# Expert shares spread over the partitions by transfers, and multiplied into the hidden tile in the second and third mixture

## The chip, the cores and the metric

The kernel runs on one core of a Trainium2 chip. The metric is the device time of one launch in microseconds. Before the change it is 2865.3 us, the median of three runs (2863.56 to 2876.27).

The core's engines run side by side and meet at semaphores: TensorE (PE) multiplies matrices and writes PSUM; VectorE (DVE) and ScalarE (ACT) work element by element on PSUM and SBUF; GpSimd (POOL) on SBUF alone; SyncE (SP) issues transfers (DMAs).

## The reference, cut to what matters

A four-layer transformer over x of 8 x 256 tokens of 128 numbers (2048 tokens). Each layer has an attention part and a feed-forward part. The feed-forward part of layers 1, 2 and 3 is a mixture of 8 experts with two experts chosen for each token. With xn the normalised token, s_e the share of expert e for that token (zero for the six that were not chosen), a mixture computes

```
y = sum over e of  down_e( silu(gate_e(xn)) * linear_e(xn) * s_e )
x = x + y
```

The kernel computes all eight experts for all tokens. The hidden width is 512 in the first mixture, 256 in the third and 128 in the second. Since linear_e is a matrix product without a bias, the share may be multiplied into its input, into its output, or into the product of both branches.

## The kernel before, in words

The program is a sequence of blocks; at the end of each block all engines meet, and a small block in which SP clears that block's semaphores follows. Attention (layers 0, 1, 3) and the local attention of layer 2 are not changed. Each mixture (`experts`) has two blocks.

The first (`route`) normalises x, splits it into a rounded part `x_high` and a rest `x_low`, scores the experts and finds the two best. The shares stand as 128 tokens x 8 experts; `pair` holds their rounded part and rest side by side, and TensorE transposes it (L1360) so that `shares` has 16 rows, one for each expert and part, and 2048 columns. ScalarE and VectorE each copy two of its four pieces out of PSUM.

The second block does the products. Its unit is a step v: one chunk of 128 hidden units of one expert e (`chunks` is 4, 1 and 2 in mixtures 1, 2 and 3), for a group of 512 tokens. There are 4 groups r, so 128, 32 and 64 steps. All products are in split precision: three matmuls of 512 columns each (`product`, L1468 to L1470). In a step the engines do, in this order of the code:

- TensorE: three matmuls for the gate branch `g_ps`, three for the linear branch `l_ps`, in the first chunk of an expert one more (`share`, L1476) for the expert two ahead, and three for the down product `y_ps` of the step three before (`DOWN_LAG`). The share matmul multiplies the 16 rows of `shares` by a selecting matrix so that all 128 partitions of `share_ps` hold expert e's shares.
- ScalarE: silu of the gate (L1558), the rounding of the scaled input `xc_high` once an expert (L1538), and of the previous step's hidden tile `hid_high` (L1544). In group 0 of mixtures 1 and 3, at the first chunk of an expert, it also rounds the weights of a later expert (`split_high`, L1406), for which it waits for their load.
- VectorE: `hid` = gated times linear (L1625), once an expert `xc` = xn times `share_ps` (L1607), and `hid_low` of the previous step (L1611).
- GpSimd: `xc_low` once an expert (L1584), and in group 0 the rest of the weights `w_low` (L1410).

The linear branch reads `xc_high` and `xc_low`, so it waits for the chain share matmul, xc, xc_high, xc_low, which runs two experts ahead. Two buffers of each PSUM tile let TensorE run at most two steps ahead of silu and of `hid`. SP loads the selecting matrix (L1458) and then the weights of the experts that `route` has not loaded (6, 0 and 4 in the three mixtures), with two staging buffers in mixture 1 and four in mixture 3.

## Time and profile before

| | |
|---|---|
| median of three runs | 2865.3 us |
| the profiled execution's own time | 2862.82 us |
| its span, first to last instruction | 2861.0 us |
| TensorE busy | 2572.0 us, 90% |
| VectorE busy | 2230.0 us, 78% |
| ScalarE busy | 1981.8 us, 69% |
| GpSimd busy | 674.9 us, 24% |
| mean granted TensorE clock | 0.915 |

The three blocks of products last, from SP's first transfer in them to SP's first transfer behind them, 302.07, 106.04 and 164.98 us. The rest of the span is attention, the quantised feed-forward part and the routing blocks. Busy shares are averages over stages with different limits, so a change in one stage is read in that stage. Clock 1.00 is 2.4 GHz and 0.50 is 1.2 GHz. Times of matmuls overlap: the start of one to the start of the next tells what a matmul costs, not its duration.

### The profile page before, as it was taken

The numbers are of one execution on the slowest core, as the hardware profiler recorded it, in microseconds if no ns is written. First come the engines' busy times: TensorE is split into PE (matmuls) and PEld (weight loads), VectorE is DVE, ScalarE is ACT, GpSimd is POOL, SyncE is SP. The second block draws the span as 40 slices with busy tenths as digits, with TensorE's granted clock in tenths as the row PEclk, the third lists the DMA queues.
The fourth block names the chain that finished last, engine by engine and source line by source line (L and its number), as shares of the span: only waits on it lengthen the run. The fifth ranks groups of instructions, "written<-read, shape, count | busy, mean of one in ns | idle before, by whom it ended". The sixth has DMA issues, their size and how long they took to land. (4 is left out here: it accounts for less than half of the span.)

```text
span 2861.0 us, 59346 instructions
## 1 busy us (share of the span) xinstructions
PE 2572.0 (90%) x22335; PEld 1437.1 (50%) x22338; DVE 2230.0 (78%) x3236; ACT 1981.8 (69%) x4002; POOL 674.9 (24%) x621
## 2 busy tenths in 40 slices
PE   5999999995599999999779996587999999998598
PEld 2455445442344544444457774455454444443376
DVE  6888888884788888888477776567888888884687
ACT  3888888884388888888655553444688888876455
POOL 3222222220412222222041112134322222210321
PEclk7999999996599999999789997778899999997699
DMA  6334443320222222222020000002222222210100
GB/s 151 95 92 105 105 105 92 95 70 8 78 82 93 83 81 94 93 82 82 23 67 1 1 1 20 23 1 77 72 80 93 93 82 91 83 49 6 42 1 15
DMA packets 44254, 186.52 MB, mean 65 GB/s; under 512 B 8204, under 2 KB 15116, under 8 KB 43972
## 3 DMA queue, kind: packets, MB, share of 16 engines
q1 hardware_dynamic: 43400, 181.71, 20.9%
q8 instruction: 177, 2.90, 0.4%
q0 software_dynamic: 512, 1.05, 0.1%
q14 instruction: 105, 0.86, 0.1%
q10 hardware_dynamic: 60, 0.00, 0.0%
HBM read 116.11 MB, written 66.63 MB: 64 GB/s over the span
## 5 line engine op out<-in xcount | busy, mean ns | idle before, releaser
L574 DVE TENSOR_REDUCE L_partmax<-L_guard 128x2 f32<-128x804 f32 x1536 | 1471.4, 994 | 233.7 <-PE L_guard L715 208.1
L870 ACT ACTIVATE L_probs<-L_score 128x512 f32<-128x512 f32 (+1 forms) x2688 | 1365.1, 566 | 351.1 <-PE L_score L730 339.5
L748 PE MATMUL L_o_ps<-L_probs,L_vx 128*32 128x256 f32 (+1 forms) x9984 | 819.4, 401 | 3.2 <-issue 3.1
L730 PE MATMUL L_score<-L_qs,L_kst 32*128 32x256 f32 (+1 forms) x4992 | 749.9, 335 | 3.0 <-ACT L_probs L870 2.6
L715 PE MATMUL L_guard<-L_kst,L_qg 32*128 32x402 f32 x3072 | 701.9, 455 | 32.5 <-DVE L_partmax L574 13.4
L730 PEld LDWEIGHTS L_score<-L_qs,L_kst 32*128 32x128 f32 (+1 forms) x4992 | 465.8, 183 | 460.9 <-ACT L_probs L870 212.2
L715 PEld LDWEIGHTS L_guard<-L_kst,L_qg 32*128 32x128 f32 x3072 | 291.8, 187 | 173.2 <-issue 92.0
L748 PEld LDWEIGHTS L_o_ps<-L_probs,L_vx 128*32 128x32 f32 (+1 forms) x9984 | 200.1, 109 | 203.6 <-issue 97.7
L935 POOL CAST L_tqh<-L_tq 128x256 fp32r<-128x256 f32 x96 | 38.1, 396 | 1032.7 <-ACT L_tq L848 1032.2
L1558 ACT ACTIVATE e_gated<-e_g_ps 128x512 f32<-128x512 f32 x224 | 134.1, 599 | 203.5 <-PE e_g_ps L1470 202.6
L1625 DVE TENSOR_TENSOR e_hid<-e_gated,e_l_ps 128x512 f32<-128x512 f32 x224 | 154.1, 688 | 111.9 <-PE e_l_ps L1470 101.9
L1611 DVE TENSOR_TENSOR e_hid_low<-e_hid,e_hid_high 128x512 fp32r<-128x512 f32 x224 | 217.9, 973 | 13.4 <-ACT e_hid_high L1544 13.0
L1584 POOL TENSOR_TENSOR e_xc_low<-e_xc,e_xc_high 128x512 fp32r<-128x512 f32 x96 | 126.1, 1314 | 371.7 <-ACT e_xc_high L1538 371.0
L922 POOL TENSOR_TENSOR L_vx<-L_vc,L_bv 128x416 f32<-128x416 f32 x96 | 101.5, 1068 | 233.1 <-PE L_o_ps L748 172.9
L1544 ACT ACTIVATE e_hid_high<-e_hid 128x512 fp32r<-128x512 f32 x224 | 139.5, 623 | 11.2 <-DVE e_hid L1625 11.2
L669 PE MATMUL L_score<-L_wv,L_ctxT 128*128 128x128 f32 (+1 forms) x624 | 96.1, 297 | 21.9 <-DMA L_bo<-in_L_xcond_bo 21.9
L1410 POOL TENSOR_TENSOR e_w_low<-e_w_stage,e_w_high 128x1536 fp32r<-128x1536 f32 (+2 forms) x24 | 54.2, 2259 | 258.9 <-ACT e_w_high L1406 258.1
L666 PE MATMUL L_score<-L_ctxT,L_wk 128*128 128x512 f32 x192 | 97.0, 592 | 11.2 <-DMA L_ctxT<-in_ctxT 11.2
L669 PEld LDWEIGHTS L_score<-L_wv,L_ctxT 128*128 128x128 f32 (+1 forms) x624 | 78.4, 196 | 48.2 <-DMA L_bo<-in_L_xcond_bo 22.4
L1468 PE MATMUL e_y_ps<-e_hid_high,e_w_high 128*128 128x512 f32 x224 | 97.7, 436 | 4.5 <-DVE e_hid_low L1611 4.2
L599 DVE RECIPROCAL L_rcp<-L_guard 128x8 f32<-128x8 f32 x96 | 19.9, 208 | 96.8 <-PE L_guard L695 96.8
L1468 PE MATMUL e_l_ps<-e_xc_high,e_w_high 128*128 128x512 f32 x224 | 91.7, 410 | 2.7 <-POOL e_xc_low L1584 2.7
(282 smaller groups left out, 2829.6 us busy)
## 6 DMA issues: line engine op xcount, KB each, us to landing
L_kst<-key_stacks SPq DMA_DIRECT2D x96, 800.5 KB, 4.4
key_stacks<-L_khigh SPq DMA_DIRECT2D x46, 800.5 KB, 6.8
L_ctxT<-in_ctxT SPq DMA_DIRECT2D x26, 800.5 KB, 4.4
key_stacks<-L_klow SPq DMA_DIRECT2D x23, 800.5 KB, 7.6
e_w_stage<-in_L_experts SPq DMA_DIRECT2D x8, 768.0 KB, 4.5
key_stacks<-ones_line SPq DMA_DIRECT2D x48, 100.1 KB, 4.9
e_w_stage<-in_L_experts SPq DMA_DIRECT2D x8, 384.0 KB, 4.9
e_w_stage<-in_L_experts SPq DMA_DIRECT2D x8, 192.0 KB, 3.8
```

The lines of the kernel that those rows point to most:

```text
L574: nc.vector.tensor_reduce(partmax[:, q, 2 * half:2 * half + 2, run], bank(n)[:, :].rearrange("p (a w) -> p a w", a=2)[:, :, 0:RUN], axis=A ...
L669: last = nc.tensor.matmul(ps[0:chunk_rows(chunk), i * P:(i + 1) * P], ctxT[:, keys(chunk)], wv[:, :], start=True, stop=True)
L715: last = nc.tensor.matmul(ps[:, 512 * a:512 * a + RUN], qg[s % 2][rows, q * P:(q + 1) * P], kst[g][rows, RUNS[run]:RUNS[run] + RUN], start ...
L730: done = nc.tensor.matmul(ps[0:chunk_rows(c), (c - 2 * i) * S:(c - 2 * i + 1) * S], kst[s % G][rows, keys(c)], qs[s % 2][rows, :], start=T ...
L748: last = nc.tensor.matmul(o_ps[32 * j:32 * j + 32, 0:S], vx[0:rows, g * J + j, c, :], probs[place][0:rows, c % 2, :], start=c == 0, stop=c ...
L870: nc.scalar.activation(probs[unit % PROBS][0:rows, :, :].rearrange("p c q -> p (c q)")[:, 0:wide], score_ps[n % SBANKS][0:rows, 0:wide], A ...
L1468: nc.tensor.matmul(out, w[0], x[0], start=start, stop=False)
L1544: nc.scalar.activation(hid_high[v % BUFS][:, :], hid[v % 2][:, :], ACT.Copy).then_inc(hid_high_ready, 1)
L1558: nc.scalar.activation(gated[v % 2][:, :], g_ps[v % 2][:, :], ACT.Silu).then_inc(silu_done, 1)
L1584: nc.gpsimd.tensor_tensor(xc_low[e % BUFS][:, :], xc[e % 2][:, :], xc_high[e % BUFS][:, :].bitcast(F32), ALU.subtract).then_inc(xc_low_rea ...
L1611: nc.vector.tensor_tensor(hid_low[v % BUFS][:, :], hid[v % 2][:, :], hid_high[v % BUFS][:, :].bitcast(F32), ALU.subtract).then_inc(hid_low ...
L1625: nc.vector.tensor_tensor(hid[v % 2][:, :], gated[v % 2][:, :], l_ps[v % 2][:, :], ALU.mult).then_inc(hid_ready, 1)
```

## The change

The rounding into `pair` is gone; the shares themselves are transposed to 8 rows in plain float32. SP writes each of the four pieces to a tensor in memory (`expert_shares`) as soon as it is copied out of PSUM, and does not wait for it in that block. In the block of products SP waits for the four writes and then reads row e of the group's shares into all 128 partitions of `spread[e]`, a transfer of 256 KB, for all eight experts of group 0, ahead of the remaining weight loads. For a later group, the transfer for expert e waits until expert e of the group before has used its buffer. The share matmuls, the selecting matrix and its rounding are gone.

Mixture 1 keeps the scaled input: `xc` = xn times `spread[e]`, now with both operands in SBUF. Mixtures 2 and 3 (`by_hidden`) have no xc, xc_high and xc_low: both branches read `x_high` and `x_low`, VectorE computes `raw` = gated times linear and then `hid` = raw times `spread[e]`, with the previous step's `hid_low` between the two. GpSimd has work there only for the weights of group 0. The semaphores of the window transfers of layer 2 and of the output move to the outer level and are no longer cleared.

```diff
 MIXTURES = {
+    1: dict(chunks=4, gated=0, linear=512, down=1024, early=2, by_hidden=False),
+    2: dict(chunks=1, gated=0, linear=128, down=256, early=E, by_hidden=True),
+    3: dict(chunks=2, gated=256, linear=0, down=512, early=4, by_hidden=True),
...
             sp.wait_ge(loaded, 32)
+            for i in range(4):
+                sp.wait_ge((shares_by_scalar, shares_by_vector)[i % 2], i // 2 + 1)
+                sp.dma_start(m["shares"][layer - 1, :, i * 512:(i + 1) * 512], shares[:, i * 512:(i + 1) * 512]).then_inc(m["shares_out"][i], 16)
...
-            done(nc.vector.tensor_copy(pair[:, :, 0:E], share[:, :, :]))
-            done(nc.vector.tensor_tensor(pair[:, :, E:2 * E], share[:, :, :], pair[:, :, 0:E].bitcast(F32), ALU.subtract))
...
-                    last = nc.tensor.transpose(t_ps[i][0:2 * E, k * P:(k + 1) * P], pair[:, 4 * i + k, :].bitcast(F32), m["ident"][:, :])
+                    last = nc.tensor.transpose(t_ps[i][0:E, k * P:(k + 1) * P], share[:, 4 * i + k, :], m["ident"][:, :])
...
-            sp.dma_start(select[:, :, :], t["select"]).then_inc(select_in, 16)
-            load(sp, early, E, w_in, w_low_ready)
+            for r in range(GROUPS):
+                sp.wait_ge(m["shares_out"][r], 16 * layer)
+            for r in range(GROUPS):
+                for e in range(E):
+                    f = r * E + e
+                    if r > 0 and by_hidden:
+                        sp.wait_ge(hid_ready, (f - E + 1) * NC)
+                    elif r > 0:
+                        sp.wait_ge(xc_ready, f - E + 1)
+                    sp.dma_start(spread[e][:, :], m["shares"][layer - 1, e:e + 1, r * W:(r + 1) * W].to_broadcast([P, W])).then_inc(spread_in[e], 16)
+                if r == 0:
+                    load(sp, early, E, w_in, w_low_ready)
...
-            pe.wait_ge(select_ready, 1)
...
-                    if c == 0:
+                    if c == 0 and not by_hidden:
                         pe.wait_ge(xc_low_ready, r * E + e + 1)
-                    if not (first and v < 2):
+                    if by_hidden and not (first and v < 2):
+                        pe.wait_ge(raw_ready, n - 1)
+                    elif not (first and v < 2):
                         pe.wait_ge(hid_ready, n - 1)
...
-                    if c == 0 and not (last and e + AHEAD >= E):
-                        share(r, e + AHEAD)
...
+                    if by_hidden:
+                        if not (first and v < 2):
+                            dve.wait_ge(hid_ready, n - 1)
+                        nc.vector.tensor_tensor(raw[v % 2][:, :], gated[v % 2][:, :], l_ps[v % 2][:, :], ALU.mult).then_inc(raw_ready, 1)
+                        if not (first and v == 0):
+                            hidden_low((v - 1) % V, n - 1)
+                        dve.wait_ge(raw_ready, n + 1)
+                        if c == 0:
+                            dve.wait_ge(spread_in[e], 16 * r + 16)
+                        if not (first and v < 2):
+                            dve.wait_ge(hid_low_ready, n - 1)
+                        nc.vector.tensor_tensor(hid[v % 2][:, :], raw[v % 2][:, :], spread[e][:, :], ALU.mult).then_inc(hid_ready, 1)
```

On TensorE, in mixture 2, one step with its neighbours. Names: `e_g_ps`, `e_l_ps` and `e_y_ps` are the gate, linear and down results.

```order
L1470 MATMUL e_l_ps<-e_xc_high,e_w_low 128x512
L1476 MATMUL e_share_ps<-e_shares,e_select_rounded 128x512
L1468 MATMUL e_y_ps<-e_hid_high,e_w_high 128x512
L1469 MATMUL e_y_ps<-e_hid_low,e_w_high 128x512
L1470 MATMUL e_y_ps<-e_hid_high,e_w_low 128x512
```

The same place after the change, in which the down product follows the linear branch directly and the linear branch reads the unscaled input.

```order
L1489 MATMUL e_l_ps<-e_x_high,e_w_high 128x512
L1490 MATMUL e_l_ps<-e_x_low,e_w_high 128x512
L1491 MATMUL e_l_ps<-e_x_high,e_w_low 128x512
L1489 MATMUL e_y_ps<-e_hid_high,e_w_high 128x512
L1490 MATMUL e_y_ps<-e_hid_low,e_w_high 128x512
L1491 MATMUL e_y_ps<-e_hid_high,e_w_low 128x512
```

On VectorE, in the looped groups of mixture 2, two steps before the change.

```order
L1625 TENSOR_TENSOR e_hid<-e_gated,e_l_ps 128x512
L1604 REGISTER_ALU
L1607 TENSOR_TENSOR e_xc<-xnT,e_share_ps 128x512
L1611 TENSOR_TENSOR e_hid_low<-e_hid,e_hid_high 128x512
L1621 REGISTER_ALU
L1625 TENSOR_TENSOR e_hid<-e_gated,e_l_ps 128x512
```

And after it, still three operations a step, of which now two read both operands from SBUF, and with the rest of the previous step between the two multiplications of this one.

```order
L1644 TENSOR_TENSOR e_raw<-e_gated,e_l_ps 128x512
L1629 TENSOR_TENSOR e_hid_low<-e_hid,e_hid_high 128x512
L1652 TENSOR_TENSOR e_hid<-e_raw,e_spread 128x512
L1639 REGISTER_ALU
L1644 TENSOR_TENSOR e_raw<-e_gated,e_l_ps 128x512
```

On SP, from the end of the routing block of mixture 1 into its block of products, before. The ISA rows are the semaphore clears.

```order
L281 ISA x20
L277 UNCONDITIONAL_BRANCH
L1456 UNCONDITIONAL_BRANCH
L1458 DMA e_select<-in_select 16x1024
L1400 DMA e_w_stage<-in_L_experts 128x1536 x6
```

After the change, four writes stand in the routing block, two more clears, and eight spreading transfers ahead of the six weight loads.

```order
L1261 DMA expert_shares<-r_shares 8x512 x4
L1222 UNCONDITIONAL_BRANCH
L282 UNCONDITIONAL_BRANCH
L285 ISA x22
L281 UNCONDITIONAL_BRANCH
L1468 UNCONDITIONAL_BRANCH
L1479 DMA e_spread<-expert_shares 128x512 x8
L1405 DMA e_w_stage<-in_L_experts 128x1536 x6
L1479 DMA e_spread<-expert_shares 128x512 x24
```

## Rows read from the trace of the kernel before

**Rows 1.** Engine busy time by stretch: the three blocks of products, start:end, length, each engine.
```profile
1443.18:1745.25 302.07, 290.61 (x1200) 223.40 (x1200) 222.82 (x293) 173.00 (x299) 64.20 (x38) 0.98 0.05 17
1871.47:1977.51 106.04, 98.24 (x336) 60.64 (x336) 73.16 (x101) 56.34 (x101) 41.34 (x33) 0.90 0.01 1
2690.58:2855.56 164.98, 157.86 (x624) 115.14 (x624) 129.08 (x165) 95.05 (x169) 48.94 (x36) 0.96 0.03 11
```

**Rows 2.** Instructions in order of time, TensorE, mixture 3: start, us, engine, line, out<-in.
```profile
2760.31 0.39 PE L1470 MATMUL e_l_ps<-e_xc_high,e_w_low 128*128 128x512 f32 x1
2760.63 0.50 PE L1476 MATMUL e_share_ps<-e_shares,e_select_rounded 16*128 16x512 f32 x1
...
2763.01 0.39 PE L1470 MATMUL e_l_ps<-e_xc_high,e_w_low 128*128 128x512 f32 x1
...
2765.05 0.39 PE L1470 MATMUL e_l_ps<-e_xc_high,e_w_low 128*128 128x512 f32 x1
```

**Rows 3.** Instructions in order of time, TensorE and its weight loads, mixture 2.
```profile
1922.80 0.39 PE L1468 MATMUL e_g_ps<-e_x_high,e_w_high 128*128 128x512 f32 x1
...
1923.39 0.19 PEld L1468 LDWEIGHTS e_l_ps<-e_xc_high,e_w_high 128*128 128x128 f32 x1 [0.17 <-POOL e_xc_low L1584]
...
1925.50 0.40 PE L1468 MATMUL e_g_ps<-e_x_high,e_w_high 128*128 128x512 f32 x1
```

**Rows 4.** Instructions in order of time, VectorE without a wait between them, mixture 2.
```profile
1962.10 0.68 DVE L1607 TENSOR_TENSOR e_xc<-xnT,e_share_ps 128x512 f32<-128x512 f32 x1
...
1962.70 0.69 DVE L1611 TENSOR_TENSOR e_hid_low<-e_hid,e_hid_high 128x512 fp32r<-128x512 f32 x1
```

**Rows 5.** Instructions in order of time, group 0 of mixture 1, where weights are split.
```profile
1479.23 0.39 PE L1468 MATMUL e_g_ps<-e_x_high,e_w_high 128*128 128x512 f32 x1
...
1482.22 3.51 POOL L1410 TENSOR_TENSOR e_w_low<-e_w_stage,e_w_high 128x1536 fp32r<-128x1536 f32 x1 [4.75 <-ACT e_w_high L1406]
...
1482.63 3.64 DVE L1611 TENSOR_TENSOR e_hid_low<-e_hid,e_hid_high 128x512 fp32r<-128x512 f32 x1 [0.35 <-ACT e_hid_high L1544]
...
1486.33 0.50 PE L1468 MATMUL e_y_ps<-e_hid_high,e_w_high 128*128 128x512 f32 x1 [0.85 <-DVE e_hid_low L1611]
```

**Rows 6.** Instructions in order of time, start of mixture 2: last share copy, first product.
```profile
1868.82 0.68 DVE L1321 CAST e_shares<-r_t_ps 16x512 fp32r<-16x512 f32 x1 [0.96 <-PE r_t_ps L1360]
...
1875.34 0.80 PE L1468 MATMUL e_g_ps<-e_x_high,e_w_high 128*128 128x512 f32 x1
```

**Rows 7.** Granted clock (after the five busy times), first product to full clock, mixtures 2, 3.
```profile
1875.34:1894.32 18.98, 18.20 (x43) 10.75 (x43) 9.22 (x15) 9.65 (x16) 6.91 (x6) 0.59 0.00 1
2694.48:2704.46 9.98, 9.19 (x21) 5.67 (x20) 4.30 (x7) 6.49 (x10) 5.65 (x4) 0.56 0.24 93
```

**Rows 8.** Instructions in order of time, weight loads and first split, mixture 3.
```profile
2690.97 1.83 SPq L1400 DMA_DIRECT2D e_w_stage<-in_L_experts  x4
...
2697.92 0.84 ACT L1406 ACTIVATE e_w_high<-e_w_stage 128x768 fp32r<-128x768 f32 x1
...
2698.91 1.83 POOL L1410 TENSOR_TENSOR e_w_low<-e_w_stage,e_w_high 128x768 fp32r<-128x768 f32 x1 [0.70 <-ACT e_w_high L1406]
```

**Rows 9.** Transfers: KB each, us to landing, 1745:1870; GB/s in 1.5 us slices, 1440:1500.
```profile
w_number<-in_numbers SPq DMA_DIRECT2D x1, 128.0 KB, 2.9
w_wc<-in_L_WcT SPq DMA_DIRECT2D x1, 128.0 KB, 2.8
...
GB/s 5 0 44 201 418 406 25 0 0 0 0 217 307 11 0 0 0 53 229 242 0 0 0 0 86 352 86 0 0 0 0 168 352 4 11 0 0 0 0 0
```

**Rows 10.** Instructions in order of time, end of mixture 2.
```profile
1969.41 0.39 PE L1470 MATMUL e_l_ps<-e_xc_high,e_w_low 128*128 128x512 f32 x1
...
1969.89 0.69 DVE L1625 TENSOR_TENSOR e_hid<-e_gated,e_l_ps 128x512 f32<-128x512 f32 x1 [0.56 <-PE e_l_ps L1470]
...
1970.50 1.48 DVE L1611 TENSOR_TENSOR e_hid_low<-e_hid,e_hid_high 128x512 fp32r<-128x512 f32 x2
1970.62 0.63 ACT L1544 ACTIVATE e_hid_high<-e_hid 128x512 fp32r<-128x512 f32 x1 [0.98 <-DVE e_hid L1625]
```

More of the change, by code:

```diff
@@ L200, in build @@
         m["rows_out"] = sem("rows_out")
+        m["window_in"] = [sem(f"window_in{b}") for b in range(B)]
+        m["stored"] = sem("out_stored")
+        m["shares"] = nc.dram_tensor("expert_shares", (3, E, TOK), F32, kind="Internal").ap()
+        m["shares_out"] = [sem(f"shares_out{i}") for i in range(TOK // EXPERT_TOK)]
         for layer in (0, 1, 3):
@@ L215, in build @@
         experts(nc, t, m, 3)
-        finish(nc, m, out, sem)
+        finish(nc, m, out)
 class Setup:
@@ L1203, with route @@
 MIXTURES = {
-    1: dict(chunks=4, gated=0, linear=512, down=1024, early=2),
-    2: dict(chunks=1, gated=0, linear=128, down=256, early=E),
-    3: dict(chunks=2, gated=256, linear=0, down=512, early=4),
+    1: dict(chunks=4, gated=0, linear=512, down=1024, early=2, by_hidden=False),
+    2: dict(chunks=1, gated=0, linear=128, down=256, early=E, by_hidden=True),
+    3: dict(chunks=2, gated=256, linear=0, down=512, early=4, by_hidden=True),
 }
-def route(nc, t, m, layer, shares, x_high, x_low, early, stages, load, split_high, split_low):
+def route(nc, t, m, layer, x_high, x_low, early, stages, load, split_high, split_low):
     tag = f"r{layer}"
@@ L1226, in sem @@
             return sems[-1]
+        shares = sb("shares", [E, TOK])
         gate = sb("gate", [P, E])
@@ L1416, in experts @@
         early = shape["early"]
-        route(nc, t, m, layer, shares, x_high, x_low, early, STAGES, load, split_high, split_low)
+        route(nc, t, m, layer, x_high, x_low, early, STAGES, load, split_high, split_low)
         sems = []
@@ L1426, in psum @@
             return ctx.enter_context(nc.psum_tensor(f"{tag}_{name}", [P, W], F32))
-        select, select_rounded = sb("select", [2 * E, E, P]), sb("select_rounded", [2 * E, E, P], F32R)
-        xc = [sb(f"xc{i}", [P, W]) for i in range(2)]
-        xc_high, xc_low = ([sb(f"xc_{part}{i}", [P, W], F32R) for i in range(BUFS)] for part in ("high", "low"))
+        by_hidden = shape["by_hidden"]
+        spread = [sb(f"spread{e}", [P, W]) for e in range(E)]
+        if by_hidden:
+            raw = [sb(f"raw{i}", [P, W]) for i in range(2)]
+            raw_ready = sem("raw_ready")
+        else:
+            xc = [sb(f"xc{i}", [P, W]) for i in range(2)]
+            xc_high, xc_low = ([sb(f"xc_{part}{i}", [P, W], F32R) for i in range(BUFS)] for part in ("high", "low"))
+            raw_ready = None
         gated = [sb(f"gated{i}", [P, W]) for i in range(2)]
@@ L1470, in product @@
                 return nc.tensor.matmul(out, w[1], x[0], start=False, stop=stop)
-            def share(r, e):
-                if not (isinstance(r, int) and r == 0 and e < 2):
-                    pe.wait_ge(xc_ready, r * E + e - 1)
-                nc.tensor.matmul(share_ps[e % 2][:, :], select_rounded[:, e % E, :], shares[:, tokens(r, e)], start=True, stop=True).then_inc(share_ready, 1)
             def product_down(v, n):
@@ L1518, in group @@
                         turn(r - 1, isinstance(r, int) and r == 1)
-            for e in range(AHEAD):
-                share(0, e)
             group(0, True, False)
@@ L1555, in group @@
                     act.wait_ge(gate_ready, n + 1)
-                    if not (first and v < 2):
+                    if by_hidden and not (first and v < 2):
+                        act.wait_ge(raw_ready, n - 1)
+                    elif not (first and v < 2):
                         act.wait_ge(hid_ready, n - 1)
@@ L1561, in group @@
                     e = (v - 1) // NC + AHEAD
-                    if (v - 1) % NC == 0 and not (first and v == 0) and not (last and e >= E):
+                    if not by_hidden and (v - 1) % NC == 0 and not (first and v == 0) and not (last and e >= E):
                         input_high(r, e)
@@ L1567, in group @@
                         take_y(r - 1, isinstance(r, int) and r == 1)
-            for e in range(AHEAD):
+            for e in range(0 if by_hidden else AHEAD):
                 input_high(0, e)
@@ L1592, in group @@
                         pool.wait_ge(w_low_ready, e + 1)
-                    if not (last and e + AHEAD >= E):
+                    if not by_hidden and not (last and e + AHEAD >= E):
                         input_low(r, e + AHEAD)
-            for e in range(AHEAD):
+            for e in range(0 if by_hidden else AHEAD):
                 input_low(0, e)
-            groups(pool, group)
+            if by_hidden:
+                group(0, True, False)
+            else:
+                groups(pool, group)
         @block.vector
@@ L1706, in local_attention @@
         place_in = sem("place_in")
-        window_in = [sem(f"window_in{b}") for b in range(B)]
+        window_in = m["window_in"]
         valid_ready, below_ready = sem("valid_ready"), sem("below_ready")
```

49 lines of the change are left out of this document (25 added, 24 removed).

## The prediction, made before the changed kernel was run

> **What bounds the kernel now.** I read the page first: TensorE is busy 90% of the span, but the change touches only the three blocks of products, so I asked for the busy times of just these stretches [rows 1]. TensorE is busy 290.61 of 302.07 us, 98.24 of 106.04 and 157.86 of 164.98; VectorE comes second with 74, 69 and 78%. Then I read each block in order of time, for what one step costs and which engine waits where.
>
> In mixture 3 [rows 2] the last linear matmul of a step starts at 2763.01 and that of the next at 2765.05: nine matmuls in 2.04 us, 0.227 us each. The step ahead, with the share matmul in it, takes 2.70 us. So a share matmul costs TensorE 0.65 us, nearly three ordinary matmuls, whatever its duration says. In mixture 2 every step has one, and a step takes 1925.50 - 1922.80 = 2.70 us, of which some tenths are also a wait for the last link of the scaled input's chain on GpSimd [rows 3]. TensorE sets the pace in all three blocks, and the share matmuls are on it.
>
> There are two places where it does not. In group 0 of mixture 1 GpSimd computes weight rests of 3.51 us. VectorE's `hid_low`, both operands in SBUF, starts beside one and lasts 3.64 us [rows 5] where it otherwise takes 0.69 [rows 4]: it stands still until GpSimd is done. TensorE then waits 0.85 us for it. And at the start of each block TensorE waits for the chain from the selecting matrix: SP's first transfer is at 1871.47 [rows 1], the first gate matmul at 1875.34 [rows 6].
>
> On that standstill: the Trainium skill (SBUF — State Buffer, section "SBUF: two separate sides") has VectorE and GpSimd hold the pair exclusively, and VectorE needs it with two SBUF inputs; by that rule, the trace agrees (3.64 us beside 3.51). It speaks against this change in one respect: xc and the new `hid` get a second SBUF operand and can now be blocked. It would cost something in group 0 alone, which I price below from rows.
>
> **The change part by part.** Share matmuls, mixture 1: 32, of which two stand in the start and six beside the weight splits of group 0. For these six, the trace shows a chain that holds TensorE: gate matmul of the first chunk at 1479.23, silu, weight rounding, weight rest 1482.22, `hid_low` until 1486.27, down product at 1486.33 [rows 5]: 7.10 us in which TensorE has 24 matmuls (5.45 us) and the share matmul. Without the share matmul the chain is as long, and TensorE waits 0.65 us more. So they gain nothing. The other 24 gain 24 x 0.65 = 15.6 us. The start: before, select transfer, rounding, share matmul, xc; after, write, spread, xc. A transfer of half the size that repeats one row over all partitions landed in 2.9 us [rows 9], close to the 3.87 us from SP's first transfer to the first product; I take even, within 1.5 us. The first weights for group 0 come later, behind 2 MB of shares, and their split holds ScalarE; at half clock two steps of TensorE cover it. Bounds for mixture 1: 11 to 17 us.
>
> Mixture 2, rebuilt from its start, since both branches need nothing but x: the first product can stand where SP's first transfer stood, 3.9 us earlier. The clock granted is 0.59 over the 18.98 us from the first product on, so TensorE was at 1.2 GHz for 18.98 x 2 x 0.41 = 15.6 us; in mixture 3 for 9.98 x 2 x 0.44 = 8.8 us [rows 7]. I take 11.5, between the two, and keep both ends. In it go 11.5 / 0.455 = 25 matmuls. To the last linear matmul there are 276, so 251 follow at 0.227: 57.1 us. I allow 1.8 us for the transposes between groups. From that matmul to the block's end it was 1977.51 - 1969.41 = 8.1 us [rows 1, 10]; now `raw` and the delayed `hid_low` come ahead of the last `hid`, 2 x 0.60 [rows 4], so 9.3. Sum 79.7 us against 106.04: 26.3 us less. With 15.6 us at the lower clock 2.0 less gain, with 8.8 us 1.4 more.
>
> Does VectorE keep up? It has three operations a step, at 0.60 us from start to start when nothing is waited for [rows 4], and one addition a group: 1.88 us of TensorE's 2.05. The narrower limit is a loop: `hid` 1969.89, `hid_high` on ScalarE 1970.62, `hid_low` (the second of the 1.48 us pair) 1971.30 [rows 10], then the next `hid` 0.60 later: 2.01 us, since in the new order, shown with the change, `hid` stands behind `hid_low`. 2.01 is under 2.05 by 0.04. The loop just fits; TensorE may run two steps ahead of `raw`, less the linear branch's own 0.7 us and `raw`'s 0.69: some 2.7 us. I take no loss; the other end is under the rivals. The spread transfers of later groups have seven steps, 14 us, to land; eight of them are 2 MB in 16.4 us, 128 GB/s where 418 GB/s were reached [rows 9].
>
> On the same transfer, the Trainium skill (DMA: Bandwidth & Descriptors, section "Anatomy of one DMA") gives 2.0 us and the bytes at 436 GB/s; an estimate from that page is 2.6 us for one spread. No run here has yet shown a spread; the sum above does not use it.
>
> Mixture 3: the start has a new obstacle. ScalarE splits expert 4's weights straight behind silu of step 0 and waits for their load. SP issued four loads in 1.83 us, 0.46 each [rows 8]; eight spreads put the first load 3.7 us back, and 2 MB plus its own 384 KB at 418 to 300 GB/s need 6 to 8 us beside a latency of 2: it lands 8 to 10 us after the block's start; I take 8.5, plus 0.84 for the split and silu of step 1: TensorE starts step 3 at 10.0, not at its unhindered 18 x 0.455 = 8.2. The other 546 matmuls up to the last linear one: 124.0 us. The clock is low for 1.5 us more: 0.8. Transposes 1.8, end 9.3 as in mixture 2. In group 0 four weight rests of 1.83 us block `hid_low` and now `hid`: up to 7.3 us of VectorE, against that 2.7 us of lead and what the half clock hides; I take 1.5 us of waiting, bounds 0 and 5. Sum 147.4 us against 164.98: 17.6 us less, bounds 12 and 21.
>
> Small things. Two VectorE operations a mixture go; SP's fourth write (0.46) comes. Nothing net, within 1 us. Semaphore clears: 20, 26 and 22 at the ends become 25, 32 and 28, the routing blocks add 2 each, local attention drops 8: 15 more. The 1.97 us from the last share copy's end, 1869.50, to 1871.47 [rows 1, 6] hold 26 clears, so one costs under 0.08; I take 0.8 us in all.
>
> Sum: 15.6 + 26.3 + 17.6 - 0.8 = 58.7 us. The profiled execution took 2862.8 us, so 2804.1; the median of the runs is 2.5 us above it, which I leave in the range.
>
> **The rivals.** (a) VectorE and ScalarE's loop becomes the bound in mixtures 2 and 3. For: only 0.04 us are free, two operations more read SBUF twice, and a semaphore wait on the instruction just ahead would add about 0.2. Against: `raw`, which `hid` waits for, stands two instructions ahead. With 0.2 more a step takes 2.21, over 96 steps 0.16 x 96 = 15 us: 2819.
>
> (b) The start of mixture 3 loses its gain: the load lands at 10 us or later, TensorE stands 3 us or more, and the clock has to rise anew (8.8 us at half speed cost 4.4 of work). For: loads behind 2 MB. Against: TensorE has run 8 us by then. With it about 6 us go: 2810.
>
> (c) Slower than before: the spreads are slow, since 128 partitions read one row of memory. At T us each, mixture 2's group takes 8T once that is over 16.4 us, mixture 3's once over 33. It eats the gain from T = 4.0 us on (mixture 2 then takes 128 us for 66, a loss of 62); at T = 5.2 mixture 2 loses 100 and mixture 3 loses 35, against 59: 2880. For: no such stream is in the trace. Against: 128 KB that repeat one row took 2.9 us, 128 KB without repeat 2.8 [rows 9].
>
> (d) The share matmuls do not shorten mixture 1 at all, because the wait moves to `hid_low` there too: 2820. Against: outside group 0 TensorE stands at nine matmuls in 2.04 us without a wait.
>
> **How the numbers follow.** Forecast 0.62, (a) 0.18, (b) 0.12, (c) 0.03, (d) 0.05. The likeliest case gives 2804. Its own bounds are 2795 (all ends good: 17 + 28 + 21 = 66, and 2 us for the small things) and 2816 (11 + 24 + 12). To reach 8 in 10 I take (b) in and most of (a): 2793 to 2820. About 0.5%, 14 us, is what a measurement can tell from no change; every case but (c) is over it on the fast side. Faster 0.95, same 0.02, slower 0.03.
>
> **What would show it.** Steps of 2.04 to 2.06 us in mixtures 2 and 3 with no waits of TensorE beyond group 0, blocks of about 80 and 147 us; in mixture 1 four steps in 8.2 us outside group 0 and still about 9.9 us an expert within it (7.10 and twelve matmuls), with a wait of 1.5 us instead of 0.85; spreads landing in about 3 us. It is wrong if `hid_high` or `hid_low` end TensorE's waits in steady steps, if `hid` waits for a spread, or if mixture 1's group 0 gets shorter.

## The result, and the profile after

The changed kernel takes 2825.6 us (median of four runs, 2823.95 to 2832.56); the kernel before, timed beside it, 2870.8 (2863.56 to 2881.03). The ratio is 0.9852, with a 95% interval of 0.9819 to 0.9886: faster by 1.1 to 1.8%. The forecast was 2804 and the range 2793 to 2820, so the sign was right and the time lies outside, 6 us above the upper end. The two medians lie 45.2 us apart.

The profiled execution took 2823.95 us, with a span of 2822.2: 38.8 less than the 2861.0 before, where 58.7 were forecast. The first reading is where these lie. I cut both spans into three stages, each from the first transpose of the shares to SP's first transfer behind the products. The busy times by stretch (start:end, length, then PE, PEld, DVE, ACT, POOL, the granted clock, DMA share, GB/s), of the kernel before:

```profile
1437.60:1745.25 307.65, 293.84 (x1216) 225.33 (x1216) 224.17 (x295) 174.17 (x301) 64.20 (x38) 0.97 0.05 16
1865.20:1977.51 112.31, 101.82 (x352) 62.59 (x352) 74.52 (x103) 57.52 (x103) 41.34 (x33) 0.88 0.00 1
2684.54:2855.56 171.02, 161.45 (x640) 117.16 (x640) 130.43 (x167) 96.23 (x171) 48.94 (x36) 0.95 0.03 10
```

and of the changed kernel, where the last three rows, for comparison with [rows 1], begin only at the first product:

```profile
1443.62:1747.76 304.14, 274.75 (x1184) 222.19 (x1184) 226.45 (x294) 173.53 (x301) 64.62 (x38) 0.96 0.16 44
1867.22:1950.95 83.73, 74.41 (x320) 59.27 (x320) 64.67 (x102) 43.00 (x71) 0.00 (x1) 0.93 0.46 102
2652.46:2816.71 164.25, 142.95 (x608) 114.59 (x608) 129.00 (x198) 84.11 (x139) 7.91 (x4) 0.93 0.23 62
...
1450.11:1747.76 297.65, 271.30 (x1168) 220.23 (x1168) 225.10 (x292) 172.36 (x299) 64.62 (x38) 0.96 0.16 45
1874.35:1950.95 76.60, 71.13 (x304) 57.36 (x304) 63.31 (x100) 41.79 (x69) 0.00 (x1) 0.95 0.50 111
2659.21:2816.71 157.50, 139.76 (x592) 112.73 (x592) 127.64 (x196) 82.90 (x137) 7.91 (x4) 0.93 0.24 64
```

The stages gain 3.5, 28.6 and 6.8 us, in sum 38.9: the whole difference. The rest of the program takes 2270 us in both. Forecast were 15.6, 26.3 and 17.6. Mixture 2 came out as worked out, better by 2.3; mixture 1 misses 12.1 and mixture 3 10.8. In both mixture 1 and mixture 3 TensorE's busy time fell (by 19.1 and 18.5 us), and most of that came back as idle time.

In mixture 3 one row tells it. In order of time, the changed kernel (idle time before an instruction and what ended it in brackets):

```profile
2659.21 0.77 PE L1489 MATMUL e_g_ps<-e_x_high,e_w_high 128*128 128x512 f32 x1 [3.56 <-PEq L281]
2659.30 6.75 SPq L1479 DMA_DIRECT2D e_spread<-expert_shares  x8
...
2666.09 1.47 SPq L1405 DMA_DIRECT2D e_w_stage<-in_L_experts  x1
...
2676.63 0.84 ACT L1411 ACTIVATE e_w_high<-e_w_stage 128x768 fp32r<-128x768 f32 x1 [15.16 <-DMA e_w_stage<-in_L_experts]
...
2678.01 0.80 PE L1489 MATMUL e_g_ps<-e_x_high,e_w_high 128*128 128x512 f32 x1 [11.57 <-ACT e_gated L1573]
```

SP needs 6.75 us to issue eight spreads, the first weight load follows at 2666.09 (before, it went out 0.4 us after the block's start, [rows 8]), and its split can start at 2676.63. ScalarE waits 15.16 us for it, in program order ahead of the next silu, so TensorE stands for 11.57 us. The transfers meanwhile, in windows of 1 us (the last two numbers are the DMA share and GB/s):

```profile
2664.00:2665.00 1.00, 1.00 (x4) 0.76 (x3) 0.31 (x1) 0.00 (x0) 0.00 (x0) 0.50 0.64 180
...
2666.00:2667.00 1.00, 0.45 (x2) 0.01 (x1) 0.00 (x0) 0.00 (x0) 0.00 (x0) 1.00 0.96 160
...
2668.00:2669.00 1.00, 0.00 (x0) 0.00 (x0) 0.00 (x0) 0.00 (x0) 0.00 (x0) 0.88 1.17 176
...
2672.00:2673.00 1.00, 0.00 (x0) 0.00 (x0) 0.00 (x0) 0.00 (x0) 0.00 (x0) 0.50 1.12 141
...
2676.00:2677.00 1.00, 0.00 (x0) 0.00 (x0) 0.00 (x0) 0.37 (x1) 0.00 (x0) 0.50 1.02 412
...
2660.00:2674.00 14.00, 6.45 (x17) 4.67 (x16) 1.38 (x2) 1.06 (x2) 0.00 (x0) 0.62 0.84 154
```

The spreads move at 154 GB/s over 14 us (last row), and at 176 and 141 in the two rows above whose DMA share is over 1; the weights right behind them at 412. The third number from the end is the clock: it had reached 1.00 (2666 to 2667) and is back at 0.50 when TensorE goes on.

In mixture 1 the view of waits shows the same and more. What TensorE waited for between the first product and the end of group 0, first before, then in the changed kernel:

```profile
PE e_y_ps L1468 <- DVE e_hid_low L1611: 4.2, 5, 0.8
PE e_l_ps L1468 <- POOL e_xc_low L1584: 0.8, 1, 0.8
```

```profile
PE e_y_ps L1489 <- DVE e_hid_low L1629: 8.7, 6, 2.0
PE e_g_ps L1489 <- ACT e_gated L1573: 8.6, 1, 8.6
PE e_l_ps L1489 <- POOL e_xc_low L1599: 5.6, 1, 5.6
```

The columns are total us, times, longest. The 8.6 us are the late weight load again, the 5.6 the first xc, which now waits for its spread (issued at 1450.18, 0.07 us behind the first product, so it had not to wait for the write to land), and the 8.7 are six waits for `hid_low`, which share matmuls used to fill in part: before, there were five of 0.85. ScalarE copies a group's sum (`e_ysb`) when the group is done, so these instructions are marks on the time axis. Before, and then changed:

```profile
1533.69 0.60 ACT L1550 ACTIVATE e_ysb<-e_y_ps 128x512 f32<-128x512 f32 x1 [0.24 <-PE e_y_ps L1470]
1604.68 0.60 ACT L1550 ACTIVATE e_ysb<-e_y_ps 128x512 f32<-128x512 f32 x1 [0.24 <-PE e_y_ps L1470]
...
1741.07 0.60 ACT L1550 ACTIVATE e_ysb<-e_y_ps 128x512 f32<-128x512 f32 x1 [1.79 <-PE e_y_ps L1470]
```

```profile
1550.08 0.60 ACT L1563 ACTIVATE e_ysb<-e_y_ps 128x512 f32<-128x512 f32 x1 [0.24 <-PE e_y_ps L1491]
1615.85 0.60 ACT L1563 ACTIVATE e_ysb<-e_y_ps 128x512 f32<-128x512 f32 x1 [0.24 <-PE e_y_ps L1491]
...
1743.78 0.60 ACT L1563 ACTIVATE e_ysb<-e_y_ps 128x512 f32<-128x512 f32 x1 [1.78 <-PE e_y_ps L1491]
```

A steady group went from 70.99 to 65.77 us: 5.22 less, which is 8 times 0.65, exactly the price of a share matmul read from [rows 2]. From the first mark to the last, 207.38 became 193.70, a gain of 13.7. But group 0, from the first product (1447.13 before, 1450.11 now), went from 86.56 to 99.97: 13.4 lost. What remains of mixture 1's 3.5 us is the shorter way from the transposes to the first product, 6.5 us instead of 9.5.

The transfers' landing, median over the whole run, from the page:

```profile
e_spread<-expert_shares SPq DMA_DIRECT2D x96, 256.0 KB, 3.4
...
e_w_stage<-in_L_experts SPq DMA_DIRECT2D x8, 384.0 KB, 9.0
```

This median hides the bursts, since more than half of the 96 spreads go out with nothing else in flight. The same view of the eight issued together at the start of mixture 1 (1450 to 1457) and of mixture 3 (2659 to 2666):

```profile
e_spread<-expert_shares SPq DMA_DIRECT2D x8, 256.0 KB, 8.9
...
e_spread<-expert_shares SPq DMA_DIRECT2D x8, 256.0 KB, 6.4
```

A lone spread lands in 3.0 to 3.7 us, as forecast; in a burst the first takes 4.2 to 4.3 and the eighth 10.9 to 11.0. The 384 KB load behind eight of them took 9.7 us in mixture 3 (median of four) where it had taken 4.6; the 9.0 of the page mixes in the four loads of the routing block.

### The profile page after: what moved, and what is told of

Same layout as the page of the kernel before. It is cut to its first block and busy times, and to the rows that moved or that the text cites. A ratio compares the mean times of both kernels' runs of the same rounds, so it can differ in the third digit from the quotient of the medians.

```text
span 2822.2 us, 58997 instructions
## 1 busy us (share of the span) xinstructions
PE 2510.7 (89%) x22242; PEld 1428.3 (51%) x22242; DVE 2219.0 (79%) x3259; ACT 1953.5 (69%) x3938; POOL 592.0 (21%) x557
## 5 line engine op out<-in xcount | busy, mean ns | idle before, releaser
L1629 DVE TENSOR_TENSOR e_hid_low<-e_hid,e_hid_high 128x512 fp32r<-128x512 f32 x224 | 192.8, 861 | 14.2 <-ACT e_hid_high L1557 8.8
L1656 DVE TENSOR_TENSOR e_hid<-e_gated,e_l_ps 128x512 f32<-128x512 f32 x128 | 88.0, 687 | 54.9 <-PE e_l_ps L1491 34.0
L1489 PE MATMUL e_g_ps<-e_x_high,e_w_high 128*128 128x512 f32 x224 | 91.4, 408 | 30.6 <-ACT e_gated L1573 20.2
L1489 PE MATMUL e_y_ps<-e_hid_high,e_w_high 128*128 128x512 f32 x224 | 89.4, 399 | 12.8 <-DVE e_hid_low L1629 11.7
L941 POOL TENSOR_SCALAR L_tqm<-L_tqh,low_rows 128x256 f32<-128x256 f32 x96 | 88.7, 924 | 9.7
```

The costliest lines, as they stand in the source:

```text
L1489: nc.tensor.matmul(out, w[0], x[0], start=start, stop=False)
L1629: nc.vector.tensor_tensor(hid_low[v % BUFS][:, :], hid[v % 2][:, :], hid_high[v % BUFS][:, :].bitcast(F32), ALU.subtract).then_inc(hid_low ...
```

## The experiments

Theory T: eight spreads issued together move slowly because each repeats one row of memory over 128 partitions; the weight loads come late behind them, ScalarE and with it TensorE stand, and the clock falls. Its rivals come with each run. The diffs are shortened: they leave out semaphore increments and the counts that follow from an edit. All blocks in the results below are measured alike, from a mixture's first product to the end of its last addition: before 295.97, 99.71 and 159.00 us; changed 295.70, 73.94 and 155.38. (The 297.6 and 157.5 in the first expectations are longer stretches, up to SP's next transfer, some 2.0 us more. Their rates of 150 to 156, 190 or 209, and 310 GB/s are those of the bursts below, taken over other windows.) I judge by the blocks where only one execution was made, because the parts of the program that no edit touches differed by up to 30 us between executions. Mixture 2 lasted 73.1 to 74.0 us in every run below.

**Other rows.** The first two runs change only what a spread reads:

```diff
-  sp.dma_start(spread[e][:, :], m["shares"][layer - 1, e:e + 1, r * W:(r + 1) * W].to_broadcast([P, W]))
+  sp.dma_start(spread[e][:, :], t["ctxT"][e, :, r * W // 2:r * W // 2 + W])          # 128 rows
+  sp.dma_start(spread[e][:, :], t["ctxT"][e, 0:1, r * W // 2:r * W // 2 + W].to_broadcast([P, W]))   # one row
```

> The changed kernel, but each spread reads 128 different rows of 2 KB of an input tensor (one for each partition) instead of one row of the shares for all partitions; the scaling is therefore by other numbers. Same count, same size, same order of transfers. Theory T (the eight spreads at a block's start move at only about 150 GB/s because they repeat one row, and the weight loads behind them come late): the 1 us windows of the burst show 300 GB/s or more, the eight are through in some 7 to 8 us instead of 14.5, ScalarE's wait for expert 4's weights in mixture 3 falls from 15.2 us to 6 to 9 and TensorE's 11.6 us ahead of gate matmul 3 to under 5; mixture 3's block from 157.5 us to 148 to 151, mixture 1's from 297.6 to 289 to 293, the whole 12 to 18 us shorter. Rival R1 (a burst of 2 MB from this queue takes 14 us whatever it reads: issue and size of the pieces limit it): rate stays at 111 to 180 GB/s and nothing moves by more than 3 us.

> As the run with distinct rows, but each spread reads one 2 KB row of an input tensor for all 128 partitions; the scaling is by other numbers. Theory T (the repeated row is what limits): about 150 GB/s in the burst as in the changed kernel, ScalarE's wait in mixture 3 15 us, blocks within 2 us of 157.5 and 297.6. Rival R2 (the limit comes from the shares' own tensor in memory, written just before and 2 KB long in all a piece): 300 GB/s and the times expected of distinct rows.

Measured with 128 rows, mixture 3, the stretch of the burst by busy times, and the two instructions that wait:

```profile
2676.00:2684.00 8.00, 4.38 (x16) 3.14 (x14) 1.38 (x2) 0.60 (x1) 0.00 (x0) 0.90 0.97 303
```

```profile
2685.53 0.84 ACT L1411 ACTIVATE e_w_high<-e_w_stage 128x768 fp32r<-128x768 f32 x1 [8.61 <-DMA e_w_stage<-in_L_experts]
...
2686.92 0.79 PE L1489 MATMUL e_g_ps<-e_x_high,e_w_high 128*128 128x512 f32 x1 [6.53 <-ACT e_gated L1573]
```

303 GB/s; ScalarE waits 8.61 us instead of 15.16, TensorE 6.53 instead of 11.57. The blocks are 286.14 and 148.82 us, 9.6 and 6.6 less than changed. So the rival that any burst of this size takes 14 us is out. (The whole took 2832.9 us in its one run and was not shorter; the excess is in the untouched parts.) Even 128 rows leave more than half of the stand: that part is the order of the transfers, not their rate. I had expected under 5 us.

With one row of an input, in the same views:

```profile
2663.00:2671.00 8.00, 4.43 (x14) 3.17 (x12) 1.38 (x2) 0.00 (x0) 0.00 (x0) 0.82 0.92 216
```

```profile
2674.44 0.84 ACT L1411 ACTIVATE e_w_high<-e_w_stage 128x768 fp32r<-128x768 f32 x1 [11.58 <-DMA e_w_stage<-in_L_experts]
```

216 GB/s, between the two; blocks 290.78 and 151.73. Neither the theory (150, with the blocks unchanged) nor its rival (300) said this: one repeated row is slow, and one row of the shares is slower still.

**Order of the transfers.** Interleaved: each weight load goes out behind the spread that is needed ahead of it.

```diff
+  ahead = e - (0 if by_hidden else 1)
+  if r == 0 and 0 <= ahead < len(free):
+      sp.dma_start(w_stage[:, free[ahead] % STAGES, :], t[f"L{layer}_experts"][:, free[ahead], :])
```

> The changed kernel with SP's transfers of the start in another order: in mixture 3 each weight load of experts 4 to 7 stands behind spreads 0 to 3, in mixture 1 the loads of experts 2 and 3 behind spreads 1 and 2. Nothing else. Theory T (loads late behind slow spreads cost TensorE 8.6 and 11.6 us, and the clock falls in the stand): in mixture 3 ScalarE waits under 5 us for expert 4's weights, TensorE goes on without a stand over 3 us, block 145 to 150 us instead of 157.5; mixture 1 block 287 to 293 instead of 297.6; the whole 2806 to 2814, ratio to the kernel before 0.978 to 0.981. Rival R3 (the loss of mixture 1 and 3 against the forecast lies in VectorE's blocked operations of group 0 and not in the loads): under 5 us gained, the stands of TensorE reappear ahead of the down product with hid_low as what ends them.

Measured: 2809.0 us, ratio to before 0.9796 (0.9730 to 0.9863); blocks 286.35 and 143.85, as expected. The split of expert 4 in mixture 3:

```profile
2659.54 0.84 ACT L1411 ACTIVATE e_w_high<-e_w_stage 128x768 fp32r<-128x768 f32 x1 [3.08 <-DMA e_w_stage<-in_L_experts]
```

5.3 us after the first product (2654.22) instead of 17.4, the same bytes from the same rows. TensorE's longest wait in the block is 1.08 us, for hid_low. So mixture 3's loss is the weights coming late, all of it: the forecast for this block, 147.4 up to SP's next transfer, which is 2.1 us behind the last addition, is met (146.0).

The other order, all weights ahead of all spreads:

```diff
+  for e in range(early, min(E, early + STAGES)):
+      sp.dma_start(w_stage[:, e % STAGES, :], t[f"L{layer}_experts"][:, e, :])
   for r in range(GROUPS):
       for e in range(E):
```

> SP issues the weight loads of the start ahead of the eight spreads, in mixtures 1 and 3. Theory T: the loads land early (split in mixture 3 at 5 to 6 us after the first product), and now the first spread is late: 1.5 MB at 380 GB/s is 4 us more. In mixture 3, where the first hid needs it and TensorE can run two steps ahead, TensorE stands 2 to 5 us once; block 145 to 149 us, between the changed kernel's 155.4 (first product to last addition) and the interleaved one's 143.9. In mixture 1 the first linear product waits for xc: 8 to 10 us instead of 5.65; block 289 to 294 of 295.7. If the order of the transfers doesn't matter (R1), both blocks stay within 2 us of the changed kernel's.

```profile
2666.90 0.50 PE L1496 MATMUL e_l_ps<-e_x_high,e_w_high 128*128 128x512 f32 x1 [2.14 <-DVE e_raw L1651]
```

Mixture 3: the split 4.7 us after the first product and one stand of 2.14 us, where the first hid waits for its spread; block 145.32. Mixture 1: 8.74 us of waiting ahead of the first linear product, block 286.72, 2 us better than I expected. Weights first is nearly as good as interleaving; only spreads first is bad.

**Two copies.** The shares are written twice, and a spread is two transfers of 64 partitions from different copies.

```diff
+  for c in range(2):
+      part = slice(c * P // 2, (c + 1) * P // 2)
+      sp.dma_start(spread[e][part, :], m["shares"][layer - 1, e, c:c + 1, r * W:(r + 1) * W].to_broadcast([P // 2, W]))
```

> The shares are written to memory twice, and each spread is two transfers of 64 partitions, the one from the first copy, the other from the second. Found so far, at the start of mixture 3: eight spreads from one row of the shares move at some 150 GB/s and expert 4's weights are split 17.4 us after the first product; from one row of an input tensor 190 GB/s and 13.8 us; from 128 different rows some 310 GB/s and 10.9 us. If the many readers of one row limit the rate (Theory T), two rows give more, 200 GB/s or over, and the split stands at 12 to 15 us, although SP now issues 16 transfers at 0.47 us. If what limits is that the row was just written or lies in the shares' tensor (R2), the rate stays at 150 GB/s and the split at 17 us or later.

**Own rows.** In mixture 3 only, a spread is again two transfers of 64 partitions, which now read 96 different rows of the shares' tensor:

```diff
+  rows = m["shares"].rearrange("l e (i w) -> (l e i) w", w=W)
+  for at in (0, 64):
+      sp.dma_start(spread[e][at:at + 64, :], rows[at // 2:at // 2 + 64, :])
```

> In mixture 3 alone, each spread reads 96 different rows of 2 KB of the shares' own tensor (two transfers of 64 partitions, rows 0 to 63 and 32 to 95) instead of one row for all; the scaling there is by other numbers. Two transfers from two rows gave 141 GB/s over the burst, 128 rows of an input tensor 303, one row of an input tensor 209, one row of the shares 156. If the number of different rows decides (Theory T as it stands after the two copies), the burst goes at 250 to 310 GB/s; SP's 16 issues at 0.63 us hold the weight loads until 10 us after the first product all the same, and the split stands at 13 to 15 us instead of 18.6. If it is the shares' tensor itself (R2), the rate stays at 140 to 160 and the split at 18 us or more.

The bursts by busy times, first two copies, then own rows:

```profile
2663.00:2678.00 15.00, 5.64 (x16) 4.07 (x15) 1.38 (x2) 0.64 (x2) 0.00 (x0) 0.73 0.76 141
```

```profile
2672.00:2683.00 11.00, 5.36 (x16) 3.86 (x14) 1.38 (x2) 0.60 (x1) 0.00 (x0) 0.66 0.67 199
```

Two copies missed the theory's 200 GB/s: 141, the split 18.6 us after the first product, block 156.61. I took this for a sign that the shares' tensor itself is slow. Own rows say no: the same tensor and the same pace of issue, and the burst keeps up with SP (the DMA share is 0.67, so the queues were not full), the split comes at 14.6 us although its load was issued at 10.7, block 152.53. The 250 GB/s expected could not show, since 16 issues in 10.6 us let no more than about 200 through. So the number of different rows tells: at nearly the same pace of issue 141 GB/s with two and 199 with 96 in the shares' tensor, and 216 with one against 303 with 128 in an input. Two are no better than one. Where between 2 and 96 it turns stays open, and so does why an input's row is faster than a row of the shares: that the row was written just before is not ruled out, since 64 of the 96 rows had been written by the earlier mixtures. The Trainium skill (DMA: Bandwidth & Descriptors, section "Latency and other measured facts") lists copies that drop from 207 to 103 GB/s when the rows of the partitions lie a large power of two apart, and infers partitions meeting in one memory channel; a pitch of zero is not in its list, and no run here shows the mechanism.

**Mixture 1 alone.** Its code as before (here `experts_old`), mixtures 2 and 3 as changed.

```diff
-                experts(nc, t, m, 1)
+                experts_old(nc, t, m, 1)
```

> Mixture 1 with the code of the kernel before (selecting matrix and share matmuls), mixtures 2 and 3 as in the changed kernel. Mixture 1 gained only 3.5 us by the two traces where 15.6 were forecast. If 24 share matmuls of 0.65 us left and some 12 us went back at the start of group 0 (Theory T), this kernel is 2 to 5 us slower than the changed one, block 302 us. Rival R4 (the small gain is drift between executions, the real one is the forecast 15 us): this kernel is 12 to 16 us slower than the changed one. Rival R5 (share matmuls cost nothing in mixture 1): it is as fast or faster.

Measured 2830.5 us, ratio to before 0.9863 (0.9807 to 0.9918). The intervals of this ratio and of the changed kernel's overlap, so the 4.9 us between the whole times show nothing by themselves. The blocks do: 295.97 us with the old code, as in the kernel before, against 295.70 in the changed kernel, and 295.67 in the run with own rows, whose mixture 1 is the changed one. The small gain of mixture 1 is real and no drift between executions.

**Weight rests in pieces.** Group 0 of mixture 1 has a second brake, the one I had read from [rows 5]. In the changed kernel, in order of time:

```profile
1500.52 3.48 POOL L1415 TENSOR_TENSOR e_w_low<-e_w_stage,e_w_high 128x1536 fp32r<-128x1536 f32 x1 [4.76 <-ACT e_w_high L1411]
...
1500.93 3.63 DVE L1629 TENSOR_TENSOR e_hid_low<-e_hid,e_hid_high 128x512 fp32r<-128x512 f32 x1 [0.35 <-ACT e_hid_high L1557]
...
1504.61 0.50 PE L1489 MATMUL e_y_ps<-e_hid_high,e_w_high 128*128 128x512 f32 x1 [1.49 <-DVE e_hid_low L1629]
```

The edit, on top of the interleaved order:

```diff
-  nc.gpsimd.tensor_tensor(w_low[:, e, :], w_stage[:, e % STAGES, :], w_high[:, e, :].bitcast(F32), ALU.subtract).then_inc(ready, 1)
+  for at in range(0, COLS, COLS // 3):
+      cols = slice(at, at + COLS // 3)
+      last = nc.gpsimd.tensor_tensor(w_low[:, e, cols], w_stage[:, e % STAGES, cols], w_high[:, e, cols].bitcast(F32), ALU.subtract)
+  last.then_inc(ready, 1)
```

> The interleaved kernel, and GpSimd computes each expert's weight rest in three instructions (512 columns each in mixture 1, 256 in mixture 3) instead of one. In group 0 of mixture 1 an expert takes 9.95 us where four steps of TensorE take 8.2, because hid_low waits until a rest of 3.51 us is done. Theory T (VectorE stands still while one GpSimd instruction runs and gets its turn between two): hid_low waits for a third at most, TensorE's waits of 1.49 us go, an expert takes 8.2 to 8.8 us, mixture 1's block 277 to 282 us instead of 286.4, the whole 4 to 9 us faster than interleaved. Rival R6 (GpSimd goes from one instruction into the next and VectorE gets no turn): 9.9 us an expert as before, nothing changes or up to 3 us are lost.

In order of time, one expert, and TensorE's waits in group 0:

```profile
1487.25 5.07 POOL L1419 TENSOR_TENSOR e_w_low<-e_w_stage,e_w_high 128x512 fp32r<-128x512 f32 x3 [1.47 <-ACT e_w_high L1412]
...
1487.67 1.78 DVE L1643 TENSOR_TENSOR e_hid_low<-e_hid,e_hid_high 128x512 fp32r<-128x512 f32 x1
```

```profile
PE e_l_ps L1503 <- POOL e_xc_low L1613: 5.0, 1, 5.0
PE e_y_ps L1503 <- DVE e_hid_low L1643: 1.0, 1, 1.0
```

`hid_low` lasts 1.78 us instead of 3.63, and TensorE's waits for it shrink to 1.0 us in all, from 9.9 in the interleaved kernel and 8.7 in the changed one. The three pieces take longer together (5.07 us, with VectorE's turns between them), which nobody waits for. Block 275.63 us, 10.7 less than interleaved and better than the 277 to 282 expected; mixture 3's 143.27. The whole: 2796.9 us (2789.45 to 2803.02), ratio to before 0.9776 (0.9747 to 0.9805). Its interval lies below that of the changed kernel, so this version is faster than the kernel before and than the changed one. From the interleaved kernel's (0.9730 to 0.9863) it doesn't stand apart; there the blocks tell.

Two more kernels carry the same edit: the changed kernel with the pieces and its own order of transfers, and the one of "Mixture 1 alone" with the pieces.

> The changed kernel with the rests in three instructions, transfers in the changed kernel's order. Theory T: the stands of TensorE for the weight loads stay (8.6 us in mixture 1, 11.6 in mixture 3), group 0 of mixture 1 then runs at 8.2 us an expert: block 284 to 288 us in mixture 1 (between 295.7 and 275.6), mixture 3 within 1.5 us of 155.4. If the two causes are one (R7: the loads are late only because TensorE is), mixture 1 comes out at 276 to 280.

> Mixture 1 with the code of the kernel before (share matmuls), mixtures 2 and 3 as changed, and weight rests in three instructions everywhere; transfers not interleaved. It tells what the share matmuls of mixture 1 are worth once nothing else holds group 0. Theory T: an expert of group 0 takes four steps and a share matmul, 8.2 + 0.65 = 8.9 us instead of 9.95, mixture 1 from its first product to the copy of group 0's sum 79 to 81 us instead of 86.57, the later groups 70.98 us each as before against 65.77 without share matmuls; block 288 to 291 us. Then the whole change is worth 13 to 15 us in mixture 1 under e7's conditions (275.6). Rival: the block comes out at 281 or less, and the pieces, not the change, made e7's gain.

The first: blocks 284.88 and 154.52, the stands of 8.8 and 11.9 us are all there. The two causes are separate: of the 20.1 us between the changed mixture 1 and the one with both edits, the pieces alone give 10.8 and the order alone 9.4. The second: block 289.58, with group 0 at 80.20 us from its first product to its mark, as expected, and the later groups at 70.97. Against the 275.63 of the changed kernel with interleaved order and pieces ("e7" in the expectation), the change with its transfers in good order is then worth 14.0 us in mixture 1.

**Both order and copies.** The edits of the interleaved kernel and of the two copies together.

> Interleaved transfers and two copies of the shares together. With the loads in time there is no stand left that the rate of the spreads could shorten in mixture 3: block within 1 us of 143.9. In mixture 1 the first linear product waits for the first spread alone (4.94 us); two halves of it issued one after the other bring 0.5 us more or less. Theory T: whole within 3 us of the interleaved kernel by the blocks; if it is over 4 us shorter in the blocks, the rate costs elsewhere too.

Blocks 284.61 and 144.83, one 1.7 less and one 1.0 more than interleaved alone. So two copies bring next to nothing here either. Whether a higher rate would is not shown, since two copies had not raised it; the first linear product of mixture 1 still waits 4.75 us for its chain from the first spread, and with 128 rows it had waited 4.00 instead of 5.65.

## Why the prediction was wrong, point by point

- **What a share matmul costs, 0.65 us.** Right: 5.22 us for eight, in each steady group of mixture 1. "24 x 0.65 = 15.6" measured 13.7 between the first and the last mark, because 21 share matmuls stood there (8, 8 and 5), and 21 x 0.65 is 13.7. The other three of the 24 stood ahead of the first mark.
- **The six of group 0 gain nothing.** Right: 9.93 us from one split of an expert to the next (rests at 1490.59 and 1500.52), TensorE's wait 1.49 instead of 0.85. I took the 3.51 us of the rest as given; the run with the rests in pieces shows that it was the nearer gain.
- **The start of mixture 1, "even, within 1.5 us".** The first failed step. Group 0 lost 13.4 us. 4.9 us more than before are the wait for the first xc (5.65 against 0.79). The sum compared one spread with the way to the first *gate* product, which no longer waits for it, and left out that the first *linear* product is due 1.5 us later and then waits for spread, xc, rounding and rest. 8.6 us are the weight load, waved off in one sentence, "at half clock two steps of TensorE cover it", without working out when it lands. It was split 18.9 us after the first product, and two steps end at 12.3. The order of the transfers alone brought back 9.4 us. The account of this stretch: TensorE's idle time rose by 17.9 us (4.9, 8.6, and 4.5 more ahead of `hid_low`), its busy time fell by only 4.5, though nine share matmuls of 0.65 had gone; the rest is an estimate for the lower clock, 0.90 against 0.94.
- **The load in mixture 3 "lands 8 to 10 us after the block's start; I take 8.5".** The second failed step, and the same one: it was split at 17.4, and TensorE stood for 11.57 us. The term was mis-sized in three parts. SP's issue of the eight spreads was put at 3.7 us and took 6.75. The rate "418 to 300 GB/s" came from a transfer of distinct rows and was measured at 154 for repeated ones; the 2.9 us of a single 128 KB transfer [rows 9] was the evidence that one row for all partitions costs nothing, but a lone transfer leaves the queues partly idle and says little of eight in a row. The 2.6 us drawn from the Trainium skill (DMA: Bandwidth & Descriptors, section "Anatomy of one DMA") are that section's fit for transfers that GpSimd issues, and for one alone; the spreads, issued by SP, took 3.0 to 3.7 us alone and up to 11.0 in a burst. And the bytes ahead of the load: with 128 rows the split was still at 10.9, beyond my upper end, as two megabytes ahead of a needed load are 7 us at 300 GB/s, and its latency comes on top.
- **Rival (b)** had the mechanism, with its bound of 10 us and the clock rising anew, and 6 us of cost. It was right in mixture 3 at nearly double the price (10.1 us more than forecast in the block), and wrongly confined to it: mixture 1 had the same stand. At 0.12 it was too cheap; the range reached 2820 by it and would have had to count it twice.
- **Mixture 2.** Right, 28.6 against 26.3. The clock was at 1.00 after 6 us instead of 11.5, worth 2.8:

```profile
1874.35:1880.50 6.15, 6.15 (x15) 4.87 (x16) 1.96 (x3) 3.00 (x4) 0.00 (x0) 0.52 0.77 128
...
1894.00:1936.00 42.00, 42.00 (x192) 34.62 (x191) 39.95 (x64) 26.34 (x44) 0.00 (x0) 1.00 0.46 123
```

In the second row TensorE is busy 42.00 of 42.00 us: the steady steps have no wait at all. The end took 9.8 us (from the last linear matmul, 1941.13, to 1950.95) where 9.3 were forecast. Against it, 3.1 us pass between the last share copy and the first product, where the forecast had kept the 1.97 from that copy to SP's first transfer.
- **Rival (a), the loop of VectorE and ScalarE,** did not happen. `hid` to `hid`, in order of time:

```profile
1885.11 0.68 DVE L1652 TENSOR_TENSOR e_hid<-e_raw,e_spread 128x512 f32<-128x512 f32 x1
...
1887.10 0.68 DVE L1652 TENSOR_TENSOR e_hid<-e_raw,e_spread 128x512 f32<-128x512 f32 x1
```

1.99 us, the loop forecast at 2.01 just fits under TensorE's 2.05. **(c)** did not happen: eight spreads take 14.5 us and not 32, and later groups have time for them. But it priced the slowness only where it delays hid, and not for what is queued behind. (Its 2880 doesn't follow from its own terms either: losses of 100 and 35 us against 59 give about 2939.) `hid` did wait for a spread, which I had named as a sign of being wrong: 0.32 us once in mixture 2 and 0.70 once in mixture 3, both in the first steps, and no wait of TensorE came of it. **(d)** is refuted by the steady groups.

## What to carry over

Bytes that are put on a queue ahead of a load that an engine is about to need are on the critical path with the load, and their rate in a burst is to be taken from a burst, not from the landing of one. Give each new transfer the place in the queue that its due time asks for: here this alone was worth 11.5 us in mixture 3, where 128 different rows were worth 6.6, and 9.4 in mixture 1, where they were worth 9.6. And where TensorE's waits are filled by work that a change removes, look at what makes the wait, since it is then the next gain.

## What the runs showed of the hardware

- Transfers of 256 KB, 2 KB for each partition, issued back to back: 154 GB/s from one row of the shares, 216 from one row of an input, 303 from 128 rows of an input. As two transfers of 128 KB for 64 partitions each: 141 from two rows of the shares, 199 from 96 rows of the shares (held back by issue). Weight rows of 3 KB behind them: 412.
- VectorE, held by a GpSimd instruction, gets its turn between two of them: a `hid_low` beside three short rests lasted 1.78 us instead of 3.63. This is what the Trainium skill (SBUF — State Buffer, section "SBUF: two separate sides") says of the pair, held for the whole instruction; the trace agrees, and the length of GpSimd's instruction was a free choice.
- In mixture 2 the granted clock was 0.50 for the first 6 us of products here (TensorE busy throughout) and for 15.6 before (busy 14.78 us of them). In the stand of mixture 3 it fell from 1.00 to 0.50 at about 2668.9, with TensorE idle since 2666.5. It stayed at 0.50 for 13.2 us, 4.1 of them with work, so the fall itself cost some 2 us (an estimate) beside the stand's 11.57:

```profile
2668.90:2682.10 13.20, 4.09 (x10) 3.23 (x11) 4.01 (x5) 4.18 (x7) 4.09 (x2) 0.50 0.74 181
```
